# A second pair of buffers for the down weights of the routed experts, addressed by a table of constants, in a mixture-of-experts block on one core

**Profile.** How to read it: one execution, slowest core, us unless ns; L and a number is a source line. 1 busy time by engine, 2 the same in 40 slices (tenths; PEclk the granted TensorE clock), 3 DMA queues, 4 the chain that set the end, 5 groups by cost and what they waited for, 6 DMA issues and landing times.

```text
span 13067.2 us, 199937 instructions
## 1 busy us (share of the span) xinstructions
PE 12853.3 (98%) x58200; PEld 10686.0 (82%) x58201; DVE 6366.4 (49%) x7627; ACT 3504.4 (27%) x4781; POOL 7205.9 (55%) x7206
## 2 busy tenths in 40 slices
PE   9999998999999999999999999999999999999999
PEld 7888887888788888888888888888778788888888
DVE  6888887777533333343333433333443433333366
ACT  4444443333212212221212211222222211211132
POOL 6688875120256656665656655666656655655500
PEclk9999999999999999999999999999999999999999
DMA  4544444343445545565545654555665644544554
GB/s 150 157 124 120 117 127 106 83 118 84 104 97 116 116 97 116 116 142 106 133 97 116 138 114 97 133 128 140 147 147 116 167 97 97 110 97 97 105 161 156
DMA packets 1080150, 1564.13 MB, mean 120 GB/s; under 512 B 176581, under 2 KB 590017, under 8 KB 1079938
## 3 DMA queue, kind: packets, MB, share of 16 engines
q0 software_dynamic: 318112, 587.24, 25.7%
q1 hardware_dynamic: 370866, 689.25, 17.3%
q10 hardware_dynamic: 390960, 284.86, 8.1%
HBM read 995.67 MB, written 590.68 MB: 121 GB/s over the span
## 4 chain that ended last, share of the span: by engine, by line
PE 78%; issue 1%; DMA 1%; DVE 1%; ACT 1%; ACTq 0%; DVEq 0%; POOL 0%; POOLq 0%; SPq 0%
PE gps L1982 22%; PE ups L1982 22%; PE yps L1982 22%; PE xt L1946 6%; PE gps L1946 4%; PE hp L1946 4%; DMA hsd<-sig 1%; DVE wlo L1627 0%; DMA raw<-in_w_gu_dram 0%; DVEq L1137 0%; DMA xg<-xnd,xidx 0%; DMA hz<-hsd 0%; DVE xl L1627 0%; ACT whi L1492 0%; ACT whi L1497 0%
## 5 line engine op out<-in xcount | busy, mean ns | idle before, releaser
L1337 POOL DMA_INDIRECT x2d<-yrow,yidx x1086 | 1927.0, 1774 | 2554.6 <-DVE yrow L1836 2114.2
L1319 POOL DMA_INDIRECT xg<-xnd,xidx x2172 | 2186.6, 1007 | 989.4 <-issue 532.1
L1847 DVE TENSOR_TENSOR hp<-sig,ups 128x512 f32<-128x512 f32 x543 | 378.0, 696 | 3442.3 <-ACT sig L1543 2130.3
L1982 PE MATMUL gps<-whi,xh 128*128 128x512 f32 x4344 | 1692.7, 390 | 49.8 <-DVE xl L1627 43.1
L1982 PE MATMUL ups<-whi,xh 128*128 128x512 f32 x4344 | 1691.7, 389 | 0.0
L1982 PE MATMUL ups<-wlo,xh 128*128 128x512 f32 x4344 | 1691.5, 389 | 0.0
L1982 PE MATMUL gps<-wlo,xh 128*128 128x512 f32 x4344 | 1691.5, 389 | 0.0
L1982 PE MATMUL gps<-whi,xl 128*128 128x512 f32 x4344 | 1691.5, 389 | 0.0
L1982 PE MATMUL ups<-whi,xl 128*128 128x512 f32 x4344 | 1691.4, 389 | 0.0
L1982 PE MATMUL yps<-whi,xh 128*128 128x512 f32 x4344 | 1345.8, 391 | 46.3 <-DVE xl L1627 46.3
L1982 PE MATMUL yps<-wlo,xh 128*128 128x512 f32 x4344 | 1343.1, 390 | 0.0
(11 more groups left out here) (253 smaller groups left out, 24149.5 us busy)
## 6 DMA issues: line engine op xcount, KB each, us to landing
hsd<-sig ACTq DMA_DIRECT2D x2172, 64.0 KB
hz<-hsd ACTq DMA_DIRECT2D x543, 256.0 KB
raw<-in_w_gu_dram SPq DMA_DIRECT2D x128, 1024.0 KB
xg<-xnd SPq DMA_DIRECT2D x512, 128.0 KB
kT<-in_ctx_dram SPq DMA_DIRECT2D x64, 704.0 KB, 8.6
xg<-xnd,xidx POOLq DMA_INDIRECT x2172
xnd<-xn SPq DMA_DIRECT2D x65, 512.0 KB, 4.2
xin<-in_x_dram SPq DMA_DIRECT2D x64, 512.0 KB
```

Of the source, the lines that this page charges most:

```text
L1319: pool.indirect_dma_start(out=xg[:, i, q, :], out_offset=None, in_=quarter_rows, in_offset=bass.IndirectOffsetOnAxis(ap=xidx[i][:, q:q + 1 ...
L1337: pool.indirect_dma_start(out=half_rows, in_=yrow[:, i, a * 512:(a + 1) * 512], in_offset=None, out_offset=bass.IndirectOffsetOnAxis(ap=yi ...
L1847: dve.tensor_tensor(hp, hb, ups, ALU.mult).then_inc(h_done, 1)
L1982: ins = pe.matmul(ps, rows, w[:, i, :], start=first and n == 0, stop=last_one and n == 2)
```

**Starting point.**

| what | value |
| --- | --- |
| time, median of 3 runs | 13044.12 us (13040.3 to 13050.17) |
| the profiled execution's own time | 13069.08 us |
| its span in the profile | 13067.2 us |
| TensorE matmul busy | 12853.3 us, 98% |
| VectorE busy | 6366.4 us, 49% |
| ScalarE busy | 3504.4 us, 27% |
| GpSimd busy | 7205.9 us, 55% |
| mean granted TensorE clock | 0.993 of full |
| moved by DMA | 1564.13 MB, mean 120 GB/s |

**Reference program.**

```python
def _moe_forward(hidden_states, router_w, router_bias, w_gate, w_up, w_down, sw_gate, sw_up, sw_down):
    x = hidden_states.reshape(-1, H)                      # 8192 x 1024
    scores = jax.nn.sigmoid(x @ router_w)
    # the best 4 of 8 groups of experts by scores + bias, then the best 8 experts in them
    _, top_k_index = jax.lax.top_k(masked, K)
    tkw = scores of the chosen, normalised, times 2.5
    xs = jnp.repeat(x, K, axis=0)[sort_idx]               # rows sorted by expert
    gate = jax.lax.ragged_dot(xs, w_gate, group_sizes)    # w_gate 32 x 1024 x 512
    up = jax.lax.ragged_dot(xs, w_up, group_sizes)
    down = jax.lax.ragged_dot(jax.nn.silu(gate) * up, w_down, group_sizes)   # w_down 32 x 512 x 1024
    routed = (down[unsort].reshape(T, K, H) * tkw[..., None]).sum(axis=1)
    shared = jax.nn.silu(x @ sw_gate) * (x @ sw_up) @ sw_down
    return (routed + shared).reshape(hidden_states.shape)

x = x + _L0_xattn_ref(ctx_2048, ctx_2048, _layernorm(x), L0_xattn_ssm_kernel, L0_xattn_D, 8)
x = x + _L0_ffn_ref(_layernorm(x), ...)
```

**Patch.** The two down units of an expert get a second pair of raw buffers; expert e uses the pair e mod 2. ScalarE and VectorE read the first buffer's number (0 or 2) from a table in the constants and address the unit by a register. SyncE loads the down units of expert e once the down units of expert e-2 are split, behind the gate and up units of e. The space comes from the split buffers, which go from seven to six units each (two operands of the shared expert move to a buffer `back`, the turned rows and one raw unit to `front`; the new pairs share the room of both). At the end of the shared gate and up products three of the four units of the first expert are split before the tiles, where it was two before. On the last tile the shared down product's first weight is split after the silu.

```diff
-C_N = C_QUAD + 1
+C_TURN = C_QUAD + 1
+C_N = C_TURN + E
...
+    c.view(np.int32)[:, C_TURN:C_TURN + E] = DN * (np.arange(E) % 2)
...
-        whi = sb("whi", [P, OPS, STRIPS, STRIP], F32R)
-        wlo = sb("wlo", [P, OPS, STRIPS, STRIP], F32R)
-        raw = sb("raw", [P, 5, STRIPS, STRIP])
-        xT = sb("xT", [P, 2, KX, P])
+        whi = sb("whi", [P, UNITS, STRIPS, STRIP], F32R)
+        wlo = sb("wlo", [P, UNITS, STRIPS, STRIP], F32R)
+        raw = sb("raw", [P, GU, STRIPS, STRIP])
+        with ExitStack() as pairs_only:
+            front = pairs_only.enter_context(nc.sbuf_tensor("front", [P, DN, STRIPS, STRIP], F32))
+            back = pairs_only.enter_context(nc.sbuf_tensor("back", [P, DN, STRIPS, STRIP], F32R))
+        down_raw = sb("down_raw", [P, 2 * DN, STRIPS, STRIP])
...
+        def down_units(eng, e):
+
+            first = eng.value_load(con[0:1, bass.ds(C_TURN + e, 1)].bitcast(I32), min_val=0, max_val=DN)
+            return [down_raw[:, bass.ds(first + q, 1), :, :].rearrange("p o k x -> p (o k) x") for q in range(DN)]
...
-            def load_expert_unit(e, q):
-                unit = A["w_gu"][bass.ds(e * GU + q, 1)] if q < GU else A["w_dn"][bass.ds(e * DN + q - GU, 1)]
-                sp.dma_start(units[q], unit.rearrange("o j p x -> p (o j) x")).then_inc(w_ld[q], 16)
+            def load_gate_unit(e, q):
+                unit = A["w_gu"][bass.ds(e * GU + q, 1)]
+                sp.dma_start(raw[:, q, :, :], unit.rearrange("o j p x -> p (o j) x")).then_inc(w_ld[q], 16)
+
+            def load_down_unit(e, slot, q):
+                unit = A["w_dn"][bass.ds(e * DN + q, 1)]
+                sp.dma_start(down_raw[:, DN * slot + q, :, :], unit.rearrange("o j p x -> p (o j) x"))\
+                    .then_inc(w_ld[GU + q], 16)
...
-            with sp.Fori(1, E) as e:
-                for q in range(UNITS):
-                    if q < GU:
+            sp.wait_ge(done, done_at(T4, GATES))
+            for q in range(DN):
+                sp.wait_ge(w_ld[GU + q], 16)
+                load_down_unit(1, 1, q)
+            for q in range(GU):
+                sp.wait_ge(lo_gu, q + 1)
+                load_gate_unit(1, q)
+            with sp.Fori(0, (E - 2) // 2) as turn:
+                for slot in range(2):
+                    e = 2 * turn + 2 + slot
+                    for q in range(GU):
                         sp.wait_ge(lo_gu, GU * (e - 1) + q + 1)
-                    else:
-                        sp.wait_ge(lo_dn, DN * (e - 1) + q - GU + 1)
-                    load_expert_unit(e, q)
+                        load_gate_unit(e, q)
+                    for q in range(DN):
+                        sp.wait_ge(w_ld[GU + q], 16 * e)
+                    for q in range(DN):
+                        sp.wait_ge(lo_dn, DN * (e - 2) + q + 1)
+                        load_down_unit(e, slot, q)
...
             def split_dn(e):
+                down_unit = down_units(act, e)
                 for q in range(DN):
                     act.wait_ge(w_ld[GU + q], 16 * (e + 1))
-                    act.activation(whi[:, GU + q + 1, :, :], units[GU + q], ACT.Copy).then_inc(hi_dn, 1)
+                    act.activation(whi[:, GU + q, :, :], down_unit[q], ACT.Copy).then_inc(hi_dn, 1)
...
             def split_dn(e):
+                down_unit = down_units(dve, e)
                 for q in range(DN):
                     dve.wait_ge(hi_dn, DN * e + q + 1)
-                    low(wlo[:, GU + q, :, :], units[GU + q], whi[:, GU + q + 1, :, :]).then_inc(lo_dn, 1)
+                    low(wlo[:, GU + q, :, :], down_unit[q], whi[:, GU + q, :, :]).then_inc(lo_dn, 1)
...
+                if over:
+                    split_gu(0, range(1))
                 keep_1(p)
                 if t is not None:
                     w_high(B11, t)
                 if over:
-                    split_gu(0, range(1))
+                    split_gu(0, range(1, 2))
                 high(T3, p)
                 keep_5(p)
...
                 if over:
-                    split_gu(0, range(1, 2))
+                    split_gu(0, range(2, 3))
...
-                if last:
-                    w_high(B21, 2)
                 if c.on(1):
                     new_weights(act, c, 1, lambda e: (act.wait_ge(gu_first, t + 1), split_gu(e, range(1))))
...
                 act.activation(hb, gps, ACT.Silu).then_inc(silu_done, 1)
+                if last:
+                    w_high(B21, 2)
```

More of the change, by code:

```diff
@@ L1077, in feed_forward @@
                    T4: lambda s: bank_a[s]}
+        op_hi = {o: whi[:, i, :, :] for i, o in enumerate((B21, B11, T1, T2, B22, T4))}
+        op_hi[T3] = back[:, 0, :, :]
+        op_lo = {o: wlo[:, o, :, :] for o in range(UNITS)}
+        op_lo[T4] = back[:, 1, :, :]
+        op_raw = [front[:, 0, :, :] if i == GU else raw[:, i, :, :] for i in RAW_OF]
+        xT_flat = front[:, 1, :, :].rearrange("p k x -> p (k x)")
+        xT = xT_flat.rearrange("p (i k t) -> p i k t", i=2, t=P)
         turned_h = (yrow[:, 0, I:2 * I], yrow[:, 1, 0:I])
         kept_1 = hz[:, :, :, :].rearrange("p q k s -> p (q k s)")
-        kept_2 = {False: yrow[:, 1, I:2 * I], True: raw[:, 4, 1, :]}
-        kept_5 = {False: yrow[:, 0, 0:I], True: raw[:, 4, 0, :]}
+        kept_2 = {False: yrow[:, 1, I:2 * I], True: front[:, 0, 1, :]}
+        kept_5 = {False: yrow[:, 0, 0:I], True: front[:, 0, 0, :]}
         scratch = raw[:, 2:4, :, :].rearrange("p u k x -> p (u k x)")
@@ L1089, in feed_forward @@
                        .rearrange("p (c e) -> p c e", e=E - 1) for i in range(2))
-        xT_flat = xT[:, :, :, :].rearrange("p i k t -> p (i k t)")
         xg_flat = xg[:, :, :, :].rearrange("p i q l -> p (i q l)")
-        units = [raw[:, q, :, :] for q in range(UNITS - 1)] + [xT_flat.rearrange("p (k x) -> p k x", x=STRIP)]
         xhi, xlo = (t[:, 0:2, :, :].rearrange("p s k t -> p (s k) t") for t in (xh, xl))
@@ L1168, in load_unit @@
                 unit = A["w_sh"][4 * t + SHARED[o]] if o in SHARED else A["w_sum"][4 * t + SUMMED[o]]
-                sp.dma_start(raw[:, RAW_OF[o], :, :], unit.rearrange("j p x -> p j x")).then_inc(u_ld[RAW_OF[o]], 16)
+                sp.dma_start(op_raw[o], unit.rearrange("j p x -> p j x")).then_inc(u_ld[RAW_OF[o]], 16)
             def load_last_units(t):
@@ L1219, in gate_step @@
                     sp.wait_ge(w_lo, weight_at(T4, 2))
-                    for q in range(UNITS - 1):
-                        load_expert_unit(0, q)
+                    for q in range(GU):
+                        load_gate_unit(0, q)
+                    load_down_unit(0, 0, 0)
                 if p.at(GATES - 1):
                     sp.wait_ge(x_lo, split_at(T4, GATES))
-                    load_expert_unit(0, UNITS - 1)
+                    load_down_unit(0, 0, 1)
             def load_h(n, i):
@@ L1262, in _ @@
             keep_h(GATES - 1, 1)
-            with sp.Fori(1, E) as e:
-                for q in range(UNITS):
-                    if q < GU:
-                        sp.wait_ge(lo_gu, GU * (e - 1) + q + 1)
-                    else:
-                        sp.wait_ge(lo_dn, DN * (e - 1) + q - GU + 1)
-                    load_expert_unit(e, q)
+            sp.wait_ge(done, done_at(T4, GATES))
[8 more added lines that the diff above has]
+                    e = 2 * turn + 2 + slot
+                    for q in range(GU):
+                        sp.wait_ge(lo_gu, GU * (e - 1) + q + 1)
+                        load_gate_unit(e, q)
[4 more added lines that the diff above has]
+                        load_down_unit(e, slot, q)
             for o in (B21, B11, T1, T2):
@@ L1276, in _ @@
             load_h(GATES, 0)
-            sp.wait_ge(lo_dn, DN * (E - 1) + 1)
+            sp.wait_ge(lo_dn, DN * (E - 2) + 1)
             load_unit(B22, 2)
-            sp.wait_ge(lo_dn, DN * E)
+            sp.wait_ge(lo_dn, DN * (E - 1))
             load_h(GATES + 1, 1)
@@ L1374, in w_high @@
                 act.wait_ge(u_ld[RAW_OF[o]], load_at(o, t + 1))
-                if t == 2 and o:
-                    if o < T3:
+                if t == 2:
+                    if o < B22:
                         act.wait_ge(gu_mm, EXPERT_TILES)
+                    elif o == T3:
+                        act.wait_ge(lo_dn, DN * (E - 1) + 1)
                     else:
@@ L1381, in w_high @@
                     wait(act, done, done_at(o, t * DUOS))
-                act.activation(whi[:, o, :, :], raw[:, RAW_OF[o], :, :], ACT.Copy).then_inc(w_hi, 1)
+                act.activation(op_hi[o], op_raw[o], ACT.Copy).then_inc(w_hi, 1)
             def high(o, p, k=0):
@@ L1455, in gate_step @@
                 if over:
-                    split_gu(0, range(2, GU))
+                    split_gu(0, range(3, GU))
                 if t is not None:
@@ L1490, in split_gu @@
                     if isinstance(e, int):
-                        act.wait_ge(done, done_at(q + 1, GATES))
```

(26 more changed lines are left out.)

**Effect.** Change in run time: +0.68%.

The changed kernel takes 13136.3 us (median; 13129.55 to 13137.77) beside 13046.07 us for the kernel before: a ratio of 1.0068, 95% interval 1.0051 to 1.0086. It is about 90 us slower, where 38 us less was forecast. Its profiled execution took 13136.03 us, its span is 13134.1 us.

The account below looks back on a forecast made before the run. TensorE was taken to bound the routed stage; 40 us of stalls plus 6 us of clock less 8 us of table reads gave some 38 us off 13044: 13006 us, range 12985 to 13036.

Parts of the forecast that it names:

- the old stalls: Routed stage: TensorE's four longest waits, 43.1 us in all, in which the gate matmul waits for a split weight.
- The three long stalls: Routed stage, gate matmul waits of 11.6 to 14.9 us: three expected to go, about 40 us.
- the fourth: Last of the four longest gate matmul waits in the routed stage: part of it expected to go.
- 6 us of lower clock given back behind the stalls: Routed stage: matmuls behind stalls run at a lower granted clock; 2 us counted for each of three, 6 us gained.
- The table read: ScalarE and VectorE, each of 32 experts: one more read estimated at 0.5 us, half hidden, costing 8 us.
- The parts ahead of and behind the routed stage: The ends of the stage, where splits only change order: put at zero.
- the sum: Forecast total for the kernel: 40 + 6 - 8, some 38 us off 13044.
- the way to slower: Loads compete with gathers and hidden-row transfers, stalls stay, 32 experts pay 0.9 us each: 29 us, 13073 us; slower 0.05.

**Why the prediction was wrong.**

The main cause of the 90 us: the second pair let SyncE issue each expert's two 1 MB down loads right behind its gate and up loads: at the expert looked at they went out 19 us ahead of the split of the down weights, where they had gone out 4.4 us after its begin. So the loads are in the DMA engines while ScalarE, at the first tile of the expert before, writes that tile's hidden rows to memory (the spread, four transfers of 64 KB): there 1.95 MB of loads moved during the spread, 0.01 MB before. The spread rose from 3.26 to 7.04 us on average. ScalarE's program has the wait for it ahead of that split, so the split came later, and TensorE waited for it ahead of the down matmuls at 31 of 32 experts: 139.3 us of such waits in place of 45.2. With the down loads put back to their old moment, which puts the gate and up loads behind them back as well, the slowdown fell from 0.68% to 0.23%, although the old stalls came back. With ScalarE's down split moved ahead of its wait for the spread, and the loads as early, it fell to nothing (ratio 0.9995), and the waits to 75.0 us.

The early loads are not the down loads alone. At seven experts of one tile the freed gate and up loads collide with the spread too: with down loads of half the size the spread stayed at 6.4 to 7.2 us there, while the mean over all experts fell from 7.04 to 5.63. These seven hold 46.8 of the 139.3 us, and had 14.9 before.

- That gate and up loads, held behind the down loads, stall TensorE at experts of one tile, and that the change frees them: right. The three long stalls went, 39.7 us, forecast 40; of the fourth, 3.4 us at the first expert, nothing went.
- 6 us of lower clock given back behind the stalls: wrong in sign for the stage. Matmul busy time rose by 38.2 us. Three long stalls were traded for a dozen more shorter waits (31 ahead of the down matmuls, 19 before), and the time granted at half clock rose from 87.1 to 177.5 us; behind one wait of 4.85 us it lasted 4.4 us.
- The table read, forecast at 8 us in all (half of 0.5 us at each expert): right in kind, too small. The kernel before, with only the read and the register addresses added, took 15.8 us more (ratio 1.0014, 1.0004 to 1.0023); ScalarE's down split came 0.65 us later.
- The parts ahead of and behind the routed stage at zero: right within about 3 us. Behind it 641.0 us became 641.6; ahead of it the profiled execution is 26.4 us shorter, but 24.0 us of that lie in the convolution, which the change does not touch.
- The step that failed is a term that the sum did not have: what the earlier down loads do to the other transfers at every expert. The forecast looked at what moved at the few one-tile experts. But the new wait, for the split of two experts back, is fulfilled long before, so the down loads moved at every expert. Contention with the hidden-row transfers was named as the way to slower, but with the stalls staying and 0.9 us for an expert, 29 us in all, a price that no row gave. It came with the stalls gone, and the waits rose by 94.1 us, 2.9 for an expert. The price stood in the trace of the kernel before: at seven experts the spread already took 7.1 to 7.8 us beside weight loads, and TensorE waited 1.1 to 4.3 us.

The account of the 92.7 us by which the routed stage grew, in TensorE's time: 39.7 us less of stalls for gate and up weights, 94.1 us more of waits ahead of the down matmuls (the down waits), 38.2 us more of matmul time, put down to the lower clock. How much of the down waits is the read's and how much the loads' is bounded, not exact: the read alone added 7 us of waits. With the down loads at their old moment the kernel still took 12 us more than the kernel before with only the read (13086.28 and 13074.28 us); 9 us of that are down waits (61.3 and 52.3). Of these 3.6 us stand at the first expert, where this edit leaves the next expert's down loads early; what causes the rest stays open.

**What to carry to other kernels.**

A further buffer does not only remove a wait, it moves the transfer that waited; look up what else is on the DMA engines at the new moment, at every turn of the loop and not only at the turns that stalled. A small transfer on the critical path between two engines suffers from a burst of weight loads on another queue, and whatever stands behind its wait in an engine's program, needing it or not, is delayed with it. Here swapping two steps of ScalarE, with the loads where they were, brought the time back to that of the kernel before (ratio 0.9995), but not the forecast gain: VectorE's half of the split stood behind gathered rows that were late as well, and 75.0 us of waits were left.

**What the runs showed of the hardware that was not expected.**

How long the spread of a tile (four transfers of 64 KB) took followed the bytes of weight loads moved beside it. At the same expert it took 2.45 us beside 0.01 MB of them, 5.46 us beside 0.93 MB (down loads of half the size) and 7.39 us beside 1.95 MB, though the DMA share was 0.89 even in the first case. While both queues had work, they moved 299 packets each in 2.5 us, the spread's of about 0.5 KB and the loads' of about 2 KB.

One read of a register from a table in on-chip memory, with the addresses worked out from it, delays ScalarE's next instruction by 0.65 us (medians over 32 experts, 2.37 us in place of 1.72). A TensorE wait of 4.85 us was followed by 4.4 us at half clock; in all the stage lost 54.5 us to more idle time and 38.2 us to slower matmuls.
